# Weighted edge sums of a graph kernel: the first layer in steps of 56 columns, four input tiles, and the carry written as an addition

## The chip, the cores and the metric

The kernel runs on one core of one Trainium2 chip. The metric is device time in microseconds. Lower is better. Three runs of the kernel before gave 11040.89, 11047.85 and 11049.11 us; the median is 11047.85 us.

## The reference

Four graph layers are applied one after another to 12,500 nodes of 32 features, over 200,000 edges. Each layer normalises the nodes, computes something for each edge, sums it over the edges that share a node, and adds the result to the features. The change touches the weighted sums of the first two layers, and is meant to compute the same:

```python
# layer 0: one weight per edge, edges ordered by dst
ex = jnp.exp(e - m[dst])
denom = jax.ops.segment_sum(ex, dst, num_segments=N)
alpha = ex / denom[dst]
out = jax.ops.segment_sum(h[src] * alpha[:, None], dst, num_segments=N)
# layer 1: the same with four heads, edges ordered by src
msg = att[:, :, None] * hp[:, dst, :]
agg = jax.vmap(lambda m: jax.ops.segment_sum(m, src, num_segments=n))(msg)
```

## The kernel before

The edges are held in order of their node, 1568 to a partition on 128 partitions (`EC = 1568`), so 200,704 places with some spare ones at the end. A sum over a node's edges is then a running sum along the row of a partition that is set back to zero at each new node: a scan `s = keep * s + x`, where `keep` is 0 at the first edge of a node and 1 elsewhere. The running sums of all edges go to DRAM, and a later phase gathers the last one of each node.

`weighted_sums` (from L1051) does this. It is called twice: as `ws0` for the first layer (`W = 1`, input rows of 33 numbers from `K.rows0`, output rows of 33 numbers, 32 features and the weight itself) and as `ws1` for the second (`W = HEADS = 4`, input rows of 38, output rows of 132). Both go through the 1568 columns in stages of `CH = SG = 28`, that is 56 stages, written as a loop over groups of `NBUF = 4`. In a stage:

- SyncE loads the input tile `in{k}` (L1072, two tiles in turn), after GpSimd has used the tile two stages before. It also issues the store of a finished tile `row{k}` to DRAM (L1079). Both go through its one queue, in the written order: the load of stage t + 4, then the store of stage t.
- GpSimd multiplies the input by the weights into `acc{j}` (L1106, one instruction per head, each 128 x 896 numbers), turning the order from column-feature to feature-column, and copies the weights behind them (L1108). There are four `acc` tiles. Each has one more column in front than the stage has edges.
- VectorE copies the last column of the stage before into that front column, the carry (L1124), and then runs one scan per head over `acc{j}` (L1129, 33 x 29 = 957 numbers each). The front column of the `keep` tile is zero, so each feature's run starts from its own carry.
- ScalarE writes the widened `keep` tile into PSUM, two in turn, one repetition of the 28 columns per feature (L1140), and turns the finished `acc{j}` back to column-feature order into `row{k}` (L1147, two tiles in turn), once the store that last read this tile has landed. In its order of work the `keep` of stage t + 1 stands ahead of the turning back of stage t.

No planner is at work: each engine runs its list in order and semaphores join them. `s_terms` counts GpSimd's products, `s_acc` the finished scans, `s_row` the turned tiles, `s_out` the stores landed. A phase ends with a barrier of all engines (L79), so the next begins when the last store has landed.

One later phase bears on the prediction. `last_sums` (from L2181, the running sums of the last layer) has stages of 56 columns, four input tiles, two half-width `keep` tiles, and a carry by addition (L2312) ahead of each scan (L2313); its row tile is turned back by GpSimd (L2337) and stored by SyncE (L2214). Its loads are L2208.

Of the kernel before, what the change touches and what calls it, by code (L numbers as in the profile page):

```python
# [19 lines left out]
ALU = mybir.AluOpType  # L20
# [6 lines left out]
P = 128  # L27
N, E, D = 12500, 200000, 32
EC = 1568
# [6 lines left out]
SG = 28  # L36
STAGES = EC // SG
# [4 lines left out]
HEADS = 4  # L42
# [7 lines left out]
def phase(nc, name):  # L50
    return Phase(nc, name)
# [999 lines left out]
def weighted_sums(nc, K, name, O, rows, Win, ex, W, out):  # L1051


    CH, WO, F1, NBUF = SG, W * (D + 1), D + 1, 4
    per = W + 1
    quads = STAGES // NBUF
    with phase(nc, name) as ph:
        inp = [ph.sb(f"in{k}", [P, CH, Win]) for k in range(2)]
        acc = [ph.sb(f"acc{k}", [P, WO, CH + 1]) for k in range(NBUF)]
        row = [ph.sb(f"row{k}", [P, CH, WO]) for k in range(2)]  # L1060
        keep = [ph.ps(f"keep{k}", [P, F1, CH + 1]) for k in range(2)]
        s_in, s_row, s_out = ([ph.sem(f"{x}{k}") for k in range(2)] for x in ("in", "row", "out"))
        s_terms, s_keep, s_acc, s_own, s_z = (ph.sem(x) for x in ("terms", "keep", "acc", "own", "z"))
        with nc.Block() as block:

            @block.sync
            def _(sp):
                def load(i, j):

                    k, t = j % 2, i * NBUF + j  # L1070
                    sp.wait_ge(s_terms, per * t + per)
                    sp.dma_start(inp[k][:].rearrange("p c w -> p (c w)"),  # L1072
                                 rows.rearrange("(p c) -> p c", p=P)[:, bass.ds(t * (CH * Win), CH * Win)]).then_inc(s_in[k], 16)

                def store(i, j):

                    k, t = j % 2, i * NBUF + j
                    sp.wait_ge(s_row[k], i * 2 + j // 2 + 3)
                    sp.dma_start(out[0:EP, :].rearrange("(p c) w -> p (c w)", p=P)[:, bass.ds(t * (CH * WO), CH * WO)],  # L1079
                                 row[k][:].rearrange("p c w -> p (c w)")).then_inc(s_out[k], 16)  # L1080

                for k in range(2):
                    sp.sem_inc(s_out[k], 16)
                for j in range(NBUF):
                    load(0, j)
                with sp.Fori(0, quads - 1) as i:
                    for j in range(NBUF):
                        load(i + 1, j)
                        store(i, j)
                for j in range(NBUF):  # L1090
                    store(quads - 1, j)
                for k in range(2):
                    sp.wait_ge(s_out[k], 16 * (STAGES // 2) + 16)

            @block.gpsimd
            def _(g):
                g.sem_inc(s_terms, 2 * per)
                with g.Fori(0, quads) as i:
                    for j in range(NBUF):
                        k, t = j % 2, i * NBUF + j  # L1100
                        n = i * 2 + j // 2
                        g.wait_ge(s_in[k], 16 * n + 16)
                        g.wait_ge(s_row[k], n + 1)
                        g.wait_ge(s_acc, t + 1)
                        for h in range(W):
                            g.tensor_tensor(acc[j][:, h * D:(h + 1) * D, 1:], inp[k][:, :, 0:D].rearrange("p c d -> p d c"),  # L1106
                                            ex[:, h, bass.ds(t * CH, CH)].unsqueeze(1).to_broadcast([P, D, CH]), ALU.mult).then_inc(s_terms, 1)
                        g.tensor_copy(acc[j][:, W * D:WO, 1:], ex[:, :, bass.ds(t * CH, CH)]).then_inc(s_terms, 1)  # L1108

            @block.vector  # L1110
            def _(v):
                st = Steps(v, s_own)
                v.sem_inc(s_acc, 3)
                for k in range(2):
                    st.did(v.memset(keep[k][:, :, 0], 0.0))
                st.did(v.memset(acc[NBUF - 1][:, :, CH], 0.0))
                st.settle()
                v.sem_inc(s_z, 1)
                with v.Fori(0, quads) as i:
                    st.loop(i, NBUF * (W + 1))  # L1120
                    for j in range(NBUF):
                        k, t = j % 2, i * NBUF + j
                        v.wait_ge(s_terms, per * t + 3 * per)
                        st.did(v.tensor_copy(acc[j][:, :, 0], acc[j - 1][:, :, CH]))  # L1124
                        v.wait_ge(s_keep, t + 1)
                        st.settle()
                        for w in range(W):
                            x = acc[j][:, w * F1:(w + 1) * F1, :].rearrange("p f c -> p (f c)")
                            st.did(v.tensor_tensor_scan(x, keep[k][:].rearrange("p f c -> p (f c)"), x, 0.0, ALU.mult, ALU.add))  # L1129
                        st.settle()  # L1130
                        v.sem_inc(s_acc, 1)  # L1131
                st.end_loop(quads)
                st.step(v.tensor_copy(K.ends[:, 0:WO], acc[NBUF - 1][:, :, CH]))

            @block.scalar
            def _(act):
                def wide_keep(t, k):

                    act.wait_ge(s_acc, t + 2)
                    act.copy(keep[k][:, :, 1:], O.keep[:, bass.ds(t * CH, CH)].unsqueeze(1).to_broadcast([P, F1, CH])).then_inc(s_keep, 1)  # L1140

                def turn_back(i, j):

                    k, t = j % 2, i * NBUF + j
                    act.wait_ge(s_acc, t + 4)
                    act.wait_ge(s_out[k], 16 * (i * 2 + j // 2) + 16)
                    act.copy(row[k][:], acc[j][:, :, 1:].rearrange("p f c -> p c f")).then_inc(s_row[k], 1)  # L1147

                for k in range(2):
                    act.sem_inc(s_row[k], 2)  # L1150
                act.wait_ge(s_z, 1)
                wide_keep(0, 0)
                with act.Fori(0, quads - 1) as i:
                    for j in range(NBUF):
                        wide_keep(i * NBUF + j + 1, (j + 1) % 2)
                        turn_back(i, j)
                for j in range(NBUF):
                    if j + 1 < NBUF:
                        wide_keep((quads - 1) * NBUF + j + 1, (j + 1) % 2)
                    turn_back(quads - 1, j)  # L1160
# [1720 lines left out]
def program(nc, args, out, stop=99):  # L2881
# [15 lines left out]
    with ExitStack() as res:  # L2897
# [60 lines left out]
        with ExitStack() as lay:  # L2958
            def lsb(name, shape, dt=F32):
                return lay.enter_context(nc.sbuf_tensor(name, shape, dt))  # L2960
            vals = lsb("l1_vals", [P, HEADS, EC])
            unpack(nc, K, perm1, D + HEADS + 2, vals[:], K.b1[:], fill_s4, tab4, K.init[:, 0:HEADS])
            carries(nc, K, K.o_s)
            softmax_weights(nc, K, "sm1", K.o_s, vals[:], fill_s4, K.init[:, 0:HEADS], HEADS, 0.2)
            weighted_sums(nc, K, "ws1", K.o_s, flat(perm1), D + HEADS + 2, vals[:], HEADS, rowsS4)
# [57 lines left out]
```

## Time and profile before

| | |
|---|---|
| median of three runs | 11047.85 us |
| the profiled execution's own time | 11074.53 us |
| its span | 11072.6 us |
| busy: TensorE, VectorE, ScalarE, GpSimd | 4389.2, 6424.5, 2789.2, 7904.7 us |
| `ws0`: first load issued, first instruction of the next phase | 2313.17, 2530.03 us |
| `ws1`: first load issued, first instruction of the next phase | 5101.08, 5702.57 us |

The program is a chain of phases with a barrier between each two, so the shares of the whole span say little about any one of them, and each phase has its own bound. The two calls of `weighted_sums` are 217 and 601 us of the 11072.6. Times in the views are microseconds from the start of the span, unless marked ns; "DMA share" is the mean busy share of the core's 16 DMA engines.

### The profile page before, as it was taken

What the parts mean: (1) busy time and instruction counts of PE and PEld (TensorE: products, weight loads), DVE (VectorE), ACT (ScalarE), POOL (GpSimd) and SP (SyncE); (2) the same over time, 40 slices, a digit from 0 to 9 for tenths busy, and PEclk for the clock granted to TensorE, in tenths of its full rate; (3) what the DMA queues carried; (4) which work ended last, traced back from release to release, by engine and by line L of the source; (5) the groups of instructions that cost most, each with busy time, mean ns of one, the idle gap of its engine ahead of it and who ended that gap; (6) DMA issues with size and microseconds to landing.
All of it is one profiled execution on the core that took longest, in us unless ns stands there. A gap on an engine that the chain in (4) does not pass through costs nothing. (4 is left out here: it accounts for less than half of the span.)

```text
span 11072.6 us, 100386 instructions
## 1 busy us (share of the span) xinstructions
PE 4389.2 (40%) x23132; PEld 2373.7 (21%) x23132; DVE 6424.5 (58%) x15258; ACT 2789.2 (25%) x5562; POOL 7904.7 (71%) x7620
## 2 busy tenths in 40 slices
PE   2556772000233333310011999999971111111162
PEld 2445552000222222200011333333320000000031
DVE  7998883063555555528963999999971111111164
ACT  0001220041011111003741666666640000000053
POOL 3777777767677777775977777777757777777716
PEclk9999999999999999999999999999985555555585
DMA  6524443151222222233651222222211111111164
GB/s 246 188 28 92 110 109 55 21 163 50 70 65 63 67 65 63 67 131 125 238 173 30 38 40 39 39 39 41 41 26 31 40 38 38 40 38 38 38 233 153
DMA packets 799429, 887.88 MB, mean 80 GB/s; under 512 B 569978, under 2 KB 682371, under 8 KB 782497
## 3 DMA queue, kind: packets, MB, share of 16 engines
q1 hardware_dynamic: 533552, 500.93, 15.3%
q0 software_dynamic: 231360, 151.58, 7.7%
q10 hardware_dynamic: 34320, 233.60, 5.7%
q14 instruction: 177, 1.45, 0.1%
q8 instruction: 20, 0.33, 0.0%
HBM read 485.01 MB, written 412.47 MB: 81 GB/s over the span
## 5 line engine op out<-in xcount | busy, mean ns | idle before, releaser
L505 POOL DMA_INDIRECT net_g_st<-tab,net_g_ix x1568 | 1661.3, 1059 | 521.7 <-issue 498.3
L505 POOL DMA_INDIRECT sort_g_st<-table_rows,sort_g_ix x1568 | 1482.7, 946 | 635.9 <-issue 509.6
L1245 POOL DMA_INDIRECT perm<-pm_buf,pm_ix x1568 | 1523.8, 972 | 527.0 <-issue 496.8
L505 POOL DMA_INDIRECT z_g_st<-tabB,z_g_ix x1568 | 1516.7, 967 | 512.7 <-issue 498.9
L1485 DVE TENSOR_TENSOR net_pr<-net_pp,net_hk 128x1024 f32<-128x1024 f32 x1176 | 1411.9, 1213 | 193.9 <-PE net_pp L1591 125.4
L452 PE MATMUL pm_rk_look<-pm_rk_run_sb,pm_rk_oh_hi_t 98*128 98x128 f32 x1568 | 571.3, 488 | 1174.0 <-DVE pm_rk_before L409 1158.8
L1888 DVE TENSOR_TENSOR z_g_st<-z_a,z_g_st 128x896 f32<-128x896 f32 x56 | 61.5, 1098 | 1604.2 <-DMA z_g_st<-tabB,z_g_ix 1604.2
L1591 PE MATMUL net_pp<-net_fT,wall 32*128 32x512 f32 x4704 | 898.4, 644 | 32.0 <-DVE net_pr L1485 30.0
L1923 PE MATMUL z_p<-z_g_st,z_one 128*1 128x448 f32 x224 | 175.4, 937 | 1726.2 <-DVEq L1889 1726.2
L1600 PE MATMUL net_py<-net_pr,sel 128*32 128x512 f32 x4704 | 768.3, 614 | 0.7 <-ACT net_o L1741 0.7
L472 ACT COPY pm_rk_run_sb<-run 98x128 f32<-98x128 f32 x784 | 208.7, 266 | 1880.7 <-PE run L449 1546.9
L452 PEld LDWEIGHTS pm_rk_look<-pm_rk_run_sb,pm_rk_oh_hi_t 98*128 98x128 f32 x1568 | 411.1, 323 | 1254.6 <-DVE pm_rk_before L409 1252.9
L1106 POOL TENSOR_TENSOR ws_acc<-ws_in,l_vals 128x896 f32<-128x896 f32 x224 | 564.6, 2557 | 126.8 <-DMA ws_in<-perm 126.8
L452 PE MATMUL sort_rk_look<-sort_rk_run_sb,sort_rk_oh_hi_t 98*128 98x128 f32 x1568 | 565.9, 486 | 92.5 <-DVE sort_rk_before L409 75.8
L1129 DVE TENSOR_TENSOR_SCAN ws_acc<-ws_keep,ws_acc 128x957 f32<-128x957 f32 x280 | 583.9, 2135 | 3.9
L1910 ACT ACTIVATE z_sq<-z_g_st 128x896 f32<-128x896 f32 x56 | 53.2, 950 | 2090.8 <-DVEq L1889 2090.8
L472 ACT COPY sort_rk_run_sb<-run 98x128 f32<-98x128 f32 x784 | 208.6, 266 | 1459.9 <-issue 1010.7
L1147 ACT COPY ws_row<-ws_acc 128x924 f32<-128x924 f32 (+1 forms) x112 | 492.7, 4399 | 221.1 <-DVEq L1131 214.9
L1209 DVE CAST pm_ix<-pos 128x28 int32 (+1 forms) x56 | 10.4, 186 | 829.3 <-DMA pm_in<-fill_d 829.0
L1591 PE MATMUL net_px<-net_fT,wall 32*128 32x512 f32 x784 | 448.8, 652 | 1.9 <-ACT net_fT L1716 1.9
L452 PEld LDWEIGHTS sort_rk_look<-sort_rk_run_sb,sort_rk_oh_hi_t 98*128 98x128 f32 x1568 | 413.5, 324 | 155.6 <-DVE sort_rk_before L409 151.5
L1923 PEld LDWEIGHTS z_p<-z_g_st,z_one 128*1 128x1 f32 x224 | 19.0, 104 | 1851.6 <-DVEq L1889 1782.3
(462 smaller groups left out, 12072.5 us busy)
## 6 DMA issues: line engine op xcount, KB each, us to landing
rowsS<-ws_row SPq DMA_DIRECT2D x56, 1848.0 KB
fill_d<-sort_zero ACTq DMA_DIRECT2D x17, 3136.0 KB
sort_rk_krow<-key_rows ACTq DMA_DIRECT2D x56, 896.0 KB
pm_rk_krow<-key_rows ACTq DMA_DIRECT2D x56, 896.0 KB
unpack_in<-perm SPq DMA_DIRECT2D x8, 3724.0 KB
ws_in<-perm SPq DMA_DIRECT2D x56, 532.0 KB
fill_s<-sort_zero ACTq DMA_DIRECT2D x9, 3136.0 KB
pm_in<-fill_d SPq DMA_DIRECT2D x56, 504.0 KB
```

What stands on the lines that cost most here:

```text
L452: mm = pe.matmul(S.look[j % 2][:], S.oh_hi_t[k][:, j * P:(j + 1) * P], S.run_sb[j % 2][:], start=True, stop=True)
L472: act.copy(S.run_sb[j % 2][:], K.run[:]).then_inc(S.s_copied, 1)
L505: g.indirect_dma_start(S.st[k][:, j, :], None, S.table, bass.IndirectOffsetOnAxis(ap=S.ix[k][:, j:j + 1], axis=0)).then_inc(S.s_rows[k], 16)
L1106: g.tensor_tensor(acc[j][:, h * D:(h + 1) * D, 1:], inp[k][:, :, 0:D].rearrange("p c d -> p d c"), ex[:, h, bass.ds(t * CH, CH)].unsqueeze ...
L1129: st.did(v.tensor_tensor_scan(x, keep[k][:].rearrange("p f c -> p (f c)"), x, 0.0, ALU.mult, ALU.add))
L1147: act.copy(row[k][:], acc[j][:, :, 1:].rearrange("p f c -> p c f")).then_inc(s_row[k], 1)
L1245: g.indirect_dma_start(out, bass.IndirectOffsetOnAxis(ap=ix[k][:, j:j + 1], axis=0), buf[k][:, j, :], None).then_inc(s_put[k], 16)
L1485: v.tensor_tensor(pr[x][j][:], pp[j][:], hk[x][:].unsqueeze(1).to_broadcast([P, 2, BE]), ALU.mult).then_inc(s_pr, 1)
L1591: return pe.matmul(to, wall[32 * g:32 * g + 32, slot, :], fT[x][32 * g:32 * g + 32, :], start=True, stop=True)
L1600: mm = pe.matmul(py[32 * g:32 * g + 32, :], sel[:, n // 4, :], pr[x][j // 2][:, j % 2, :], start=n < 4, stop=n >= 2)
L1888: st.step(v.tensor_tensor(G.st[k][:], a[k][:], G.st[k][:], ALU.add))
L1923: pe.matmul(p1[:], one[:], zf[:, HW * m:HW * m + HW], start=False, stop=False, skip_group_check=True)
```

## The change

With `W = 1` a stage has 56 columns instead of 28 (28 stages in place of 56), so each load, product, row tile and store is twice as large. The `keep` tiles stay about as large as before: they hold 17 features x 57 columns instead of 33 x 29, and the scan of a stage is done in two runs, of 17 and of 16 features, with the same `keep` tile. With `W = 4` a stage keeps its 28 columns, 33 features and one scan per head. In both calls there are four input tiles with a semaphore each instead of two, and SyncE loads a tile once GpSimd has used it four stages before. In both calls the carry is no longer a copy but the sum of the last column of the stage before and a zero read from the front column of the `keep` tile in PSUM, and VectorE waits for the `keep` tile ahead of it instead of after it. SyncE has a no-operation between the wait and the issue of each load.

```diff
-    CH, WO, F1, NBUF = SG, W * (D + 1), D + 1, 4
+    CH, WO, F1, NBUF = SG if W == HEADS else 2 * SG, W * (D + 1), D + 1, 4
     per = W + 1
-    quads = STAGES // NBUF
+    stages = EC // CH
+    quads = stages // NBUF
+    runs = [(w * F1, (w + 1) * F1) for w in range(W)] if W == HEADS else [(0, F1 // 2 + 1), (F1 // 2 + 1, F1)]
+    KF = runs[0][1]
...
-        inp = [ph.sb(f"in{k}", [P, CH, Win]) for k in range(2)]
+        inp = [ph.sb(f"in{j}", [P, CH, Win]) for j in range(NBUF)]
...
-        keep = [ph.ps(f"keep{k}", [P, F1, CH + 1]) for k in range(2)]
+        keep = [ph.ps(f"keep{k}", [P, KF, CH + 1]) for k in range(2)]
...
                     sp.wait_ge(s_terms, per * t + per)
-                    sp.dma_start(inp[k][:].rearrange("p c w -> p (c w)"),
+                    sp.nop(nofuse=True)
+                    sp.dma_start(inp[j][:].rearrange("p c w -> p (c w)"),
...
-                g.sem_inc(s_terms, 2 * per)
+                g.sem_inc(s_terms, NBUF * per)
...
-                        v.wait_ge(s_terms, per * t + 3 * per)
-                        st.did(v.tensor_copy(acc[j][:, :, 0], acc[j - 1][:, :, CH]))
+                        v.wait_ge(s_terms, per * t + (NBUF + 1) * per)
                         v.wait_ge(s_keep, t + 1)
+                        st.did(v.tensor_tensor(acc[j][:, :, 0], acc[j - 1][:, :, CH], keep[k][:, 0, 0:1].to_broadcast([P, WO]), ALU.add))
                         st.settle()
-                        for w in range(W):
-                            x = acc[j][:, w * F1:(w + 1) * F1, :].rearrange("p f c -> p (f c)")
-                            st.did(v.tensor_tensor_scan(x, keep[k][:].rearrange("p f c -> p (f c)"), x, 0.0, ALU.mult, ALU.add))
+                        for f0, f1 in runs:
+                            x = acc[j][:, f0:f1, :].rearrange("p f c -> p (f c)")
+                            st.did(v.tensor_tensor_scan(x, keep[k][:, 0:f1 - f0, :].rearrange("p f c -> p (f c)"), x, 0.0, ALU.mult, ALU.add))
...
-                    act.copy(keep[k][:, :, 1:], O.keep[:, bass.ds(t * CH, CH)].unsqueeze(1).to_broadcast([P, F1, CH])).then_inc(s_keep, 1)
+                    act.copy(keep[k][:, :, 1:], O.keep[:, bass.ds(t * CH, CH)].unsqueeze(1).to_broadcast([P, KF, CH])).then_inc(s_keep, 1)
```

## Rows read from the trace of the kernel before

**Rows 1.** Windows, middle of `ws0`: busy by engine (instructions), TensorE's clock, DMA share, GB/s.

```profile
2340.00:2414.00 74.00, 0.00 (x0) 0.00 (x0) 66.85 (x41) 54.86 (x41) 53.54 (x41) 1.00 0.89 259
```

**Rows 2.** Lines by shape, `ws0`: busy us, mean ns, then idle before and releaser.

```profile
L1129 DVE TENSOR_TENSOR_SCAN ws_acc<-ws_keep,ws_acc 128x957 f32<-128x957 f32 x56 | 120.5, 2152 | 1.9
L1124 DVE COPY ws_acc<-ws_acc 128x33 f32<-128x33 f32 x56 | 64.9, 1158 | 23.9 <-DVE ws_acc L1129 17.5 <-POOL ws_acc L1108 6.3
...
L1147 ACT COPY ws_row<-ws_acc 128x924 f32<-128x924 f32 x56 | 104.6, 1867 | 61.7 <-DVEq L1131 55.6 <-DMA rowsS<-ws_row 6.2
L1140 ACT COPY ws_keep<-keep_d 128x924 f32 x52 | 48.6, 935 | 0.0
...
L1106 POOL TENSOR_TENSOR ws_acc<-ws_in,a 128x896 f32<-128x896 f32 x56 | 141.8, 2532 | 103.0 <-DMA ws_in<-rows 103.0
L1108 POOL COPY ws_acc<-a 128x28 f32 x56 | 11.8, 211 | 0.0
```

**Rows 3.** Waits, `ws0`: us in total, times, longest.

```profile
POOL ws_acc L1106 <- DMA ws_in<-rows: 103.0, 53, 50.4
```

**Rows 4.** Waits of SyncE's queue, `ws0`.

```profile
SPq L1072 <- POOL ws_acc L1108: 129.7, 54, 4.8
```

**Rows 5.** Timeline, start and end of `ws0`: start, duration, work, idle before and releaser.

```profile
2313.17 13.57 SPq L1072 DMA_DIRECT2D ws_in<-rows  x5
...
2317.11 2.52 POOL L1106 TENSOR_TENSOR ws_acc<-ws_in,a 128x896 f32<-128x896 f32 x1 [50.36 <-DMA ws_in<-rows]
...
2319.76 2.52 POOL L1106 TENSOR_TENSOR ws_acc<-ws_in,a 128x896 f32<-128x896 f32 x1
...
2327.02 0.36 SPq L1079 DMA_DIRECT2D rowsS<-ws_row  x1
...
2331.48 1.87 ACT L1147 COPY ws_row<-ws_acc 128x924 f32<-128x924 f32 x1 [0.39 <-DMA rowsS<-ws_row]
...
2519.72 0.21 POOL L1108 COPY ws_acc<-a 128x28 f32 x1
...
2522.24 0.20 DVE L1124 COPY ws_acc<-ws_acc 128x33 f32<-128x33 f32 x1 [0.23 <-DVE ws_acc L1129]
...
2524.72 1.83 ACT L1147 COPY ws_row<-ws_acc 128x924 f32<-128x924 f32 x1 [0.76 <-DVEq L1131]
...
2530.79 1.03 POOL L2385 DMA_INDIRECT n_nr_row<-rowsS,od_mend_i  x1 [10.86 <-POOLq L79]
```

**Rows 6.** Lines by shape, `last_sums`.

```profile
L2313 DVE TENSOR_TENSOR_SCAN r_acc<-r_keep,r_acc 128x912 f32<-128x912 f32 x56 | 115.2, 2057 | 1.9
L2337 POOL COPY r_row<-r_acc 128x1792 f32<-128x1792 f32 x28 | 96.6, 3450 | 99.9 <-DVE r_acc L2313 99.9
...
L2312 DVE TENSOR_TENSOR r_acc<-r_acc,r_keep 128x16 f32<-128x16 f32 x56 | 9.3, 166 | 0.0
```

**Rows 7.** Windows, `last_sums`: its first loads alone, then about one stage of its middle.

```profile
10752.00:10754.00 2.00, 0.00 (x0) 0.00 (x0) 0.00 (x0) 0.00 (x0) 0.00 (x0) 0.50 1.01 423
...
10835.00:10841.00 6.00, 2.15 (x13) 1.75 (x12) 5.70 (x7) 4.27 (x5) 3.24 (x2) 0.53 0.84 308
```

**Rows 8.** Timeline, start of `last_sums`, two of its row copies, and the phase after it.

```profile
10749.41 10.93 SPq L2208 DMA_DIRECT2D r_yi<-yrows  x5
...
10754.55 1.88 ACT L2250 ACTIVATE r_yi<-r_yi,coef 128x1792 f32<-128x1792 f32 x1 [6.94 <-DMA r_yi<-yrows]
...
10837.79 3.45 POOL L2337 COPY r_row<-r_acc 128x1792 f32<-128x1792 f32 x1 [2.76 <-DVE r_acc L2313]
...
10843.59 3.45 POOL L2337 COPY r_row<-r_acc 128x1792 f32<-128x1792 f32 x1 [2.36 <-DVE r_acc L2313]
...
10933.24 1.02 POOL L2385 DMA_INDIRECT fin_nr_row<-rowsS,os_mend_i  x1 [5.30 <-ACTq L2843]
```

**Rows 9.** Timeline, `ws1`: its first stage, one of its middle, its end.

```profile
5105.15 9.97 POOL L1106 TENSOR_TENSOR ws_acc<-ws_in,l_vals 128x896 f32<-128x896 f32 x4 [126.80 <-DMA ws_in<-perm]
...
5412.72 10.08 POOL L1106 TENSOR_TENSOR ws_acc<-ws_in,l_vals 128x896 f32<-128x896 f32 x4
...
5413.68 1.72 DVE L1124 COPY ws_acc<-ws_acc 128x132 f32<-128x132 f32 x1 [0.23 <-DVE ws_acc L1129]
...
5679.15 0.27 POOL L1108 COPY ws_acc<-l_vals 128x112 f32 x1
5680.34 0.29 DVE L1124 COPY ws_acc<-ws_acc 128x132 f32<-128x132 f32 x1 [0.23 <-DVE ws_acc L1129]
```

More of the change, by code:

```diff
@@ L1051, in weighted_sums @@
 def weighted_sums(nc, K, name, O, rows, Win, ex, W, out):
-    CH, WO, F1, NBUF = SG, W * (D + 1), D + 1, 4
+    CH, WO, F1, NBUF = SG if W == HEADS else 2 * SG, W * (D + 1), D + 1, 4
     per = W + 1
-    quads = STAGES // NBUF
+    stages = EC // CH
+    quads = stages // NBUF
+    runs = [(w * F1, (w + 1) * F1) for w in range(W)] if W == HEADS else [(0, F1 // 2 + 1), (F1 // 2 + 1, F1)]
+    KF = runs[0][1]
     with phase(nc, name) as ph:
-        inp = [ph.sb(f"in{k}", [P, CH, Win]) for k in range(2)]
+        inp = [ph.sb(f"in{j}", [P, CH, Win]) for j in range(NBUF)]
         acc = [ph.sb(f"acc{k}", [P, WO, CH + 1]) for k in range(NBUF)]
         row = [ph.sb(f"row{k}", [P, CH, WO]) for k in range(2)]
-        keep = [ph.ps(f"keep{k}", [P, F1, CH + 1]) for k in range(2)]
-        s_in, s_row, s_out = ([ph.sem(f"{x}{k}") for k in range(2)] for x in ("in", "row", "out"))
+        keep = [ph.ps(f"keep{k}", [P, KF, CH + 1]) for k in range(2)]
+        s_row, s_out = ([ph.sem(f"{x}{k}") for k in range(2)] for x in ("row", "out"))
+        s_in = [ph.sem(f"in{j}") for j in range(NBUF)]
         s_terms, s_keep, s_acc, s_own, s_z = (ph.sem(x) for x in ("terms", "keep", "acc", "own", "z"))
@@ L1068, in load @@
                 def load(i, j):
-                    k, t = j % 2, i * NBUF + j
+                    t = i * NBUF + j
                     sp.wait_ge(s_terms, per * t + per)
-                    sp.dma_start(inp[k][:].rearrange("p c w -> p (c w)"),
-                                 rows.rearrange("(p c) -> p c", p=P)[:, bass.ds(t * (CH * Win), CH * Win)]).then_inc(s_in[k], 16)
+                    sp.nop(nofuse=True)
+                    sp.dma_start(inp[j][:].rearrange("p c w -> p (c w)"),
+                                 rows.rearrange("(p c) -> p c", p=P)[:, bass.ds(t * (CH * Win), CH * Win)]).then_inc(s_in[j], 16)
                 def store(i, j):
@@ L1092, in _ @@
                 for k in range(2):
-                    sp.wait_ge(s_out[k], 16 * (STAGES // 2) + 16)
+                    sp.wait_ge(s_out[k], 16 * (stages // 2) + 16)
             @block.gpsimd
             def _(g):
-                g.sem_inc(s_terms, 2 * per)
+                g.sem_inc(s_terms, NBUF * per)
                 with g.Fori(0, quads) as i:
@@ L1101, in _ @@
                         n = i * 2 + j // 2
-                        g.wait_ge(s_in[k], 16 * n + 16)
+                        g.wait_ge(s_in[j], 16 * i + 16)
                         g.wait_ge(s_row[k], n + 1)
@@ L1105, in _ @@
                         for h in range(W):
-                            g.tensor_tensor(acc[j][:, h * D:(h + 1) * D, 1:], inp[k][:, :, 0:D].rearrange("p c d -> p d c"),
+                            g.tensor_tensor(acc[j][:, h * D:(h + 1) * D, 1:], inp[j][:, :, 0:D].rearrange("p c d -> p d c"),
                                             ex[:, h, bass.ds(t * CH, CH)].unsqueeze(1).to_broadcast([P, D, CH]), ALU.mult).then_inc(s_terms, 1)
@@ L1119, in _ @@
                 with v.Fori(0, quads) as i:
-                    st.loop(i, NBUF * (W + 1))
+                    st.loop(i, NBUF * (len(runs) + 1))
                     for j in range(NBUF):
                         k, t = j % 2, i * NBUF + j
-                        v.wait_ge(s_terms, per * t + 3 * per)
-                        st.did(v.tensor_copy(acc[j][:, :, 0], acc[j - 1][:, :, CH]))
+                        v.wait_ge(s_terms, per * t + (NBUF + 1) * per)
                         v.wait_ge(s_keep, t + 1)
+                        st.did(v.tensor_tensor(acc[j][:, :, 0], acc[j - 1][:, :, CH], keep[k][:, 0, 0:1].to_broadcast([P, WO]), ALU.add))
                         st.settle()
-                        for w in range(W):
-                            x = acc[j][:, w * F1:(w + 1) * F1, :].rearrange("p f c -> p (f c)")
-                            st.did(v.tensor_tensor_scan(x, keep[k][:].rearrange("p f c -> p (f c)"), x, 0.0, ALU.mult, ALU.add))
+                        for f0, f1 in runs:
+                            x = acc[j][:, f0:f1, :].rearrange("p f c -> p (f c)")
+                            st.did(v.tensor_tensor_scan(x, keep[k][:, 0:f1 - f0, :].rearrange("p f c -> p (f c)"), x, 0.0, ALU.mult, ALU.add))
                         st.settle()
```

## The prediction, on record before the changed kernel was run

> **What bounds the kernel now.** I read the groups of instructions of the page first, for the lines that the diff touches, and then cut the trace to the two calls. Nothing outside them changes, and each lies between two barriers, so the sum is made for each call alone and added to the program's time.
>
> In `ws0` no compute engine is full. In the window of its middle VectorE is busy 66.85 of 74 us, ScalarE 54.86 and GpSimd 53.54, while the DMA share is 0.89 at 259 GB/s [rows 1]. The 66.85 is not work: the carry copy of 33 numbers takes 1158 ns on average [rows 2], but 0.20 us at the end, where GpSimd has stopped [rows 5]. The waits say who comes last: GpSimd waits 103.0 us for its input, 50.4 of it once, before the phase; 52.6 us fall in the phase [rows 3]. SyncE in turn waits 129.7 us for GpSimd to free an input tile [rows 4]. So the bound is a loop: tile free, load issued, load landed, product. With two tiles a load has one product's time to land and needs more.
>
> GpSimd's products run from 2317.11 to 2519.93 (2519.72 + 0.21) [rows 5]: 202.8 us, or 3.62 us for each of 56 stages. With its input at hand a stage takes 2.65 us (2317.11 to 2319.76) [rows 5]; 56 of these are 148.4, and with the 52.6 of waiting 201.0.
>
> In `ws1` GpSimd has no waits once it has begun: from 5105.15 to 5679.42 it takes 574.3 us, 10.255 us for each of 56 stages [rows 9]. It is the bound there.
>
> **Part by part, `ws0`.** T is the time of one new stage of 56 columns; 28 of them replace the 202.8 us.
>
> *GpSimd.* A stage now is 2.65 us, of which the weight copy accounts for 0.17 to 0.21 [rows 2, 5], so a product takes 2.44 to 2.48 from start to start (the four heads in `ws1` give 9.97 / 4 = 2.49 [rows 9]). The new product is twice as long: at most 2 x 2.48 = 4.96. One start less is saved; a whole copy of 28 numbers takes 0.17 to 0.21, so the saving lies between 0 and 0.2. The copy of 56 numbers is put at 0.2. Together 4.96 to 5.16; I take 5.1.
>
> *DMA.* A load and a store of a new stage are 128 x 56 x 33 x 4 bytes = 0.946 MB each, 1.892 MB together. The nearest row is `last_sums`, whose stages move 0.918 MB each way in packets of 7168 bytes (here 7392): 308 GB/s at a share of 0.84 is 367 GB/s at a full share [rows 7], so 1.892 / 0.367 = 5.16 us. Its first loads alone reach 423 GB/s [rows 7]. The packets of 3696 bytes of the kernel before reach 259 / 0.89 = 291 GB/s [rows 1]; had the size of the packet no effect, T would be 6.5. I take the row of the same size. Four loads are issued before the first product and need no time later, so the mean need is a little below 5.16.
>
> *VectorE.* Scans of 17 x 57 = 969 and 16 x 57 = 912 numbers: 957 took 2152 ns and 912 took 2057 [rows 2, 6], so 2.18 + 2.06 = 4.24. The carry: 16 numbers with the same kind of operands took 166 ns [rows 6], the copy of 33 took 0.20 undisturbed [rows 5]; 0.2. The gap from a scan's end to the carry is 0.23 [rows 5]. Sum 4.7, under 5.1. The carry now waits for `keep` too; behind it on VectorE stand only its own scans, which needed `keep` before as well.
>
> *Does the carry still wait for GpSimd?* The addition in `last_sums` is never held: 166 ns on average over 56 [rows 6], though GpSimd's copy runs 3.45 of every 5.8 us beside it [rows 8]. So I count no hold.
>
> *ScalarE.* `keep` of 17 x 56 = 952 numbers: 924 took 935 ns [rows 2], so 0.96. Turning back 1848 numbers: at most 2 x 1867 = 3.73 [rows 2], less one start; 3.6. Sum 4.6 with gaps. From the end of scan t it needs these 4.6 us to have `keep` of stage t + 2 ready, which VectorE wants T + 0.23 after that moment. This fits while T is above 4.4.
>
> *The row tiles.* There are still two. A tile is filled (3.6), its store issued (about 0.2) and landed before it is filled again, within 2T. A store now takes 4.46 us from issue to release (2327.02 to 2331.48) [rows 5], with loads beside it. Twice the bytes add 0.473 / 0.367 = 1.3, a whole load ahead of it another 1.3: 5.8 to 7.1. So 2T is at least 9.6 to 10.9, T at least 4.8 to 5.45.
>
> *Four input tiles.* The load of stage t + 4 has about three stages (15 us) to land instead of one, so the stall of 52.6 us goes. Late next are GpSimd itself (5.1), the DMA engines (5.16) and the row tiles (up to 5.45), which lie close together. Three bounds near each other are not met at the largest alone; I take T = 5.3, and 28 x 5.3 = 148.4 in place of 202.8: 54.4 us less. The no-operation lies on SyncE, which is idle most of the phase [rows 4]; 28 of them, unhidden, would still be under 2 us.
>
> The rule that speaks against the 5.16 is in the Trainium skill, DMA: Bandwidth & Descriptors, "Where 436 GB/s comes from": between HBM and SBUF the HBM side, about 358 GB/s for a core, is what binds. By it the estimate is 1.892 / 0.358 = 5.29 us a stage, which would make the DMA engines the sole bound; the trace's 423 GB/s for loads alone lies above it.
>
> *Both ends.* At the start the first load is twice as long: 3.94 us from issue to product now (2313.17 to 2317.11) [rows 5], 5.14 in `last_sums` (10749.41 to 10754.55) with four loads queued [rows 8]: +1.2. At the end, from GpSimd's last instruction to the next phase's L2385 it is 10.86 now [rows 5]. After: carry 0.2, scans 4.24, turning back 3.6, gaps 0.1, and from the end of the row to L2385 5.30 as in `last_sums` [rows 8]: 13.4, so +2.6. (For a tile of half the size that last piece is 4.24: 2526.55 to 2530.79 [rows 5].)
>
> `ws0`: -54.4 + 1.2 + 2.6 = -50.6 us.
>
> **`ws1`.** GpSimd's four products take 9.97 us in the first stage, where VectorE has nothing to do, and 10.08 in the middle, where a carry copy ends between two of them [rows 9]. If the copy is all of the 0.11, its going gives 56 x 0.11 = 6.2 us; if it is ScalarE's or DMA's doing, nothing. I take half of it, 3 us. VectorE is late at the end too: the last carry begins 0.92 us after GpSimd's end (5679.42 to 5680.34), released by a scan [rows 9]. Its stage is 10.25 now only because the copy of 1.72 us waits [rows 9]; with 0.3 in its place it has over a microsecond spare, so 0.9 goes. The four input tiles bring nothing, since nothing waits for input; the first load has two more behind it, at most +0.3. `ws1`: -3.6 us.
>
> **Sum.** -50.6 - 3.6 = -54.2 us. The profiled execution of before took 11074.5 us, so 11020 in such an execution; that is 26.7 us above the median of the runs, and by the median 11047.85 - 54.2 = 10993.7, so 10994 us, 0.49% less.
>
> **The rivals.**
>
> *GpSimd alone bounds, T = 5.1.* The loads and stores keep up, as in `last_sums`, where GpSimd never waits for a store [rows 6]. 5.6 us less than the forecast; with all of the gain in `ws1`, 10985. Against it: a DMA share of 5.16 / 5.1 cannot be.
>
> *The DMA engines or the row tiles bound, T = 5.6 to 6.0.* A store stands behind a load, ScalarE is late with the tile, and `keep` behind it. For it: the share reaches only 0.84 to 0.89 in both stretches [rows 1, 7]; at 0.88, T is 5.16 / 0.88 = 5.86. 28 x (5.86 - 5.3) = 15.7 more: 11010. Against it: there the queue ran empty, and a deeper one would not.
>
> *Larger packets bring nothing.* 291 GB/s stays: T = 6.5, 33.6 us more, 11027. Against it the 367 of [rows 7].
>
> *The carry is held all the same.* Then it begins when a product of 5 us ends, and VectorE's 4.7 us still fit in T. GpSimd may be held 0.2 us a stage in turn: 28 x 0.2 = 5.6 us, 56 x 0.05 in `ws1` not gained: about 11002. The Trainium skill, SBUF — State Buffer, "Who interferes with whom", has VectorE and GpSimd exclude each other where a VectorE instruction has both inputs in SBUF; the zero in PSUM leaves one, and by that rule this rival falls.
>
> *Slower: stores behind the prefetch.* With four tiles up to four loads can stand in the one queue ahead of a store. Then a store takes about 2 us and its own 3, and four loads at 0.946 / 0.423 = 2.2 each: 13.9 us, and T = (3.8 + 13.9) / 2 = 8.8, so 246.4 in place of 202.8, +43.8 us in all with both ends and `ws1`, and 11092. It decides against the change from T = 7.24 on (28 T = 202.8 - 3.8 + 3.6). Against it: SyncE's list alternates one load, one store, and such a backlog needs DMA engines that lag for good, at 5.16 of 8.8 us of work.
>
> **How the numbers follow.** Forecast T near 5.3: 0.48, its own range 10989 to 11000. GpSimd alone: 0.19. DMA or row tiles: 0.17. Packets: 0.05. Carry held: 0.07. Stores behind loads: 0.02. What none of these foresees: 0.02. Low end: T = 5.05 and 6 us in `ws1`, 10984. High end: past the second rival, T = 6.1, 11016; above it lie the packets, the slow case and a little of the rest. About 0.2% (22 us) is what a measurement of this kernel can tell from no change. Faster by more than that holds for T under 6.45, in all cases but half of the packets, the slow case and the rest: 0.93. Within 0.2%: 0.04. Slower: 0.03.
>
> **What would show it.** In `ws0`: 28 products of 4.9 us on L1106, starting 5.1 to 5.5 apart, and waits of GpSimd for its input that are near zero after the first (waits show the four tiles right or wrong). A DMA share of 0.93 or more at about 355 GB/s; a share under 0.9 with ScalarE waiting for `rowsS<-ws_row` is the row tiles. The carry at about 0.2 us instead of 1158 ns, and 0.3 instead of 1.7 in `ws1`; stages in `ws1` of 10.17 to 10.22 us. The forecast is wrong if GpSimd still waits for loads, if a product takes much over 5 us, or if the time of another phase moves.

## The result, and the profile after

The changed kernel takes 10989.44 us, the median of five runs (10982.71 to 10991.12), against 11047.85 us before (11039.33 to 11053.14): 58.4 us less. The ratio is 0.9946, with a 95% interval from 0.9934 to 0.9957. The forecast was 10994, with a range from 10984 to 11016.

Cut at the same two places as before (first load to the next phase's first instruction), the first call went from 216.9 to 158.0 us (2311.26 to 2469.28), the second from 601.5 to 598.1. That is 62.2 us. The profiled execution fell by 83.4 us, from 11074.5 to 10991.1; the other 21 us lie in phases whose code is the same, mostly those of gathers. Whether any of them belongs to the change is not shown: the profiled execution of before was itself 26.7 us above the median of its runs. So the experiments are read by these two phases and not by total times. Where a kernel was traced twice, they repeat within 0.4 us.

Lines by shape of the first call, changed kernel (busy us, mean ns, idle before and releaser):

```profile
L1134 DVE TENSOR_TENSOR_SCAN ws_acc<-ws_keep,ws_acc 128x969 f32<-128x969 f32 x28 | 60.9, 2177 | 1.2 <-DVE ws_acc L1130 0.3
L1134 DVE TENSOR_TENSOR_SCAN ws_acc<-ws_keep,ws_acc 128x912 f32<-128x912 f32 x28 | 56.9, 2032 | 0.0
L1130 DVE TENSOR_TENSOR ws_acc<-ws_acc,ws_keep 128x33 f32<-128x33 f32 x28 | 6.1, 217 | 26.9 <-POOL ws_acc L1113 25.6 <-ACT ws_keep L1145 1.4
...
L1152 ACT COPY ws_row<-ws_acc 128x1848 f32<-128x1848 f32 x28 | 100.1, 3577 | 29.0 <-DVEq L1136 21.2 <-DMA rowsS<-ws_row 7.5
L1145 ACT COPY ws_keep<-keep_d 128x952 f32 x24 | 22.9, 956 | 0.0
...
L1111 POOL TENSOR_TENSOR ws_acc<-ws_in,a 128x1792 f32<-128x1792 f32 x28 | 137.2, 4901 | 51.4 <-DMA ws_in<-rows 51.4
L1113 POOL COPY ws_acc<-a 128x56 f32 x28 | 6.9, 245 | 0.0
```

They answer to [rows 2]. The carry is 217 ns and no longer 1158. GpSimd's idle time has shrunk from 103.0 to the 51.4 us ahead of the phase. The waits of the first call say the same, and that the row tiles were close (us, times, longest), where [rows 3] stood:

```profile
POOL ws_acc L1111 <- DMA ws_in<-rows: 51.4, 1, 51.4
DVE ws_acc L1130 <- POOL ws_acc L1113: 25.6, 26, 9.9
...
ACT ws_row L1152 <- DMA rowsS<-ws_row: 7.5, 8, 1.7
```

Two windows of the first call (busy by engine, TensorE's clock, DMA share, GB/s), against [rows 1]: GpSimd has no gap, and the DMA engines move 349 to 368 GB/s in place of 259.

```profile
2325.00:2400.00 75.00, 0.00 (x0) 0.00 (x0) 64.90 (x46) 65.99 (x30) 75.00 (x31) 1.00 0.92 349
2400.00:2450.00 50.00, 0.00 (x0) 0.00 (x0) 43.23 (x31) 44.22 (x21) 50.00 (x21) 1.00 0.94 368
```

The timeline of the changed kernel: start and end of the first call (with [rows 5]), then the first stage, a later one and the end of the second (with [rows 9]):

```profile
2311.26 10.52 SPq L1077 DMA_DIRECT2D ws_in<-rows  x5
...
2316.19 4.86 POOL L1111 TENSOR_TENSOR ws_acc<-ws_in,a 128x1792 f32<-128x1792 f32 x1 [51.37 <-DMA ws_in<-rows]
...
2456.40 0.27 POOL L1113 COPY ws_acc<-a 128x56 f32 x1
...
2470.03 1.02 POOL L2390 DMA_INDIRECT n_nr_row<-rowsS,od_mend_i  x1 [13.36 <-POOLq L79]
...
5041.56 9.97 POOL L1111 TENSOR_TENSOR ws_acc<-ws_in,l_vals 128x896 f32<-128x896 f32 x4 [127.78 <-DMA ws_in<-perm]
...
5061.88 10.01 POOL L1111 TENSOR_TENSOR ws_acc<-ws_in,l_vals 128x896 f32<-128x896 f32 x4
5062.03 0.40 DVE L1130 TENSOR_TENSOR ws_acc<-ws_acc,ws_keep 128x132 f32<-128x132 f32 x1 [1.45 <-POOL ws_acc L1113]
...
5612.44 0.44 POOL L1113 COPY ws_acc<-l_vals 128x112 f32 x1
...
5613.00 0.39 DVE L1130 TENSOR_TENSOR ws_acc<-ws_acc,ws_keep 128x132 f32<-128x132 f32 x1 [1.49 <-POOL ws_acc L1113]
```

The 28 stages of the first call run from 2316.19 to 2456.67, so T = 140.5 / 28 = 5.02 us. From issue to first product it is 4.93 us, from GpSimd's end to L2390 13.36. In the second call GpSimd works from 5041.56 to 5612.88, 10.20 us a stage.

### The profile page after: what moved, and what is told of

Its sections match the earlier page's. It is cut to its first block and busy times, and to the rows that moved or that the text cites. A ratio compares the mean times of both kernels' runs of the same rounds, so it can differ in the third digit from the quotient of the medians.

```text
span 10989.4 us, 99714 instructions
## 1 busy us (share of the span) xinstructions
PE 4389.7 (40%) x23132; PEld 2376.0 (22%) x23132; DVE 6293.5 (57%) x15230; ACT 2758.5 (25%) x5506; POOL 7870.3 (72%) x7564
## 5 line engine op out<-in xcount | busy, mean ns | idle before, releaser
L1134 DVE TENSOR_TENSOR_SCAN ws_acc<-ws_keep,ws_acc 128x957 f32<-128x957 f32 (+2 forms) x280 | 578.9, 2126 | 3.2 <-DVE ws_acc L1130 0.3
L1152 ACT COPY ws_row<-ws_acc 128x3696 f32<-128x3696 f32 (+1 forms) x84 | 488.3, 5814 | 185.3 <-DVEq L1136 177.5
L452 PEld LDWEIGHTS sort_rk_look<-sort_rk_run_sb,sort_rk_oh_hi_t 98*128 98x128 f32 x1568 | 413.7, 324 | 156.0 <-DVE sort_rk_before L409 153.4
```

The lines of the kernel that those rows point to most:

```text
L452: mm = pe.matmul(S.look[j % 2][:], S.oh_hi_t[k][:, j * P:(j + 1) * P], S.run_sb[j % 2][:], start=True, stop=True)
L1134: st.did(v.tensor_tensor_scan(x, keep[k][:, 0:f1 - f0, :].rearrange("p f c -> p (f c)"), x, 0.0, ALU.mult, ALU.add))
```

## The experiments

Each is a version of one of the two kernels, told by its edit. A version that was timed once is read by its phases only.

**One part alone: four input tiles on the kernel before** (with the no-operation ahead of each load)

```diff
-        inp = [ph.sb(f"in{k}", [P, CH, Win]) for k in range(2)]
+        inp = [ph.sb(f"in{j}", [P, CH, Win]) for j in range(NBUF)]
...
-                g.sem_inc(s_terms, 2 * per)
+                g.sem_inc(s_terms, NBUF * per)
```

> The kernel before with one part alone: four input tiles. 28 columns and the carry as a copy stay. The first call's phase (first load to the next phase's first instruction) took 216.9 us before and 158.0 with the whole change. Theory A (packets of 3696 bytes limit the DMA engines to 259 / 0.89 = 291 GB/s): a stage of 28 columns needs 0.946 MB / 0.291 = 3.25 us against GpSimd's 2.65, so the products take 56 x 3.3 = 185 and the phase about 199 us, GpSimd still waiting some 35 us for loads, DMA share near 1. Theory B (the DMA engines were never the limit, only the missing tiles): a stage takes 2.65 to 2.7 us, the phase 163 to 166 us, and GpSimd waits for no load after the first; then the step to 56 columns is worth only some 5 to 8 us. Second call: 601.5 us as before within 1, under both.

Measured: first call 189.8 us, second 601.2. Between the theories: 27 us of the 59 come from the tiles alone, yet GpSimd still waits 76.0 - 50.1 = 26 us for loads at only 288 GB/s over the call. Waits of its engines and of SyncE's queue in the first call:

```profile
POOL ws_acc L1108 <- DMA ws_in<-rows: 76.0, 39, 50.1
...
SPq L1081 <- ACT ws_row L1149: 111.5, 56, 6.2
SPq L1073 <- POOL ws_acc L1110: 4.5, 1, 4.5
```

SyncE no longer waits for GpSimd to free a tile ([rows 4]: 129.7 us, now 4.5). It stands at its stores, and each load is issued behind one.

**Two input tiles again, in the changed kernel**

```diff
-        inp = [ph.sb(f"in{j}", [P, CH, Win]) for j in range(NBUF)]
+        inp = [ph.sb(f"in{k}", [P, CH, Win]) for k in range(2)]
...
-                g.sem_inc(s_terms, NBUF * per)
+                g.sem_inc(s_terms, 2 * per)
```

> The changed kernel with two input tiles again; 56 columns, half-width keep and the addition stay. Theory A (a load has one product of 4.9 us to land, and needs longer with a store beside it): a load of 0.946 MB takes 2 + 2.6 us alone and up to 2.6 more behind a store, so it lands 4.6 to 7.1 us after it is issued; with 5.9 the pair of stages takes 5.0 + 0.2 + 5.9 = 11.1, T = 5.55, and the phase 158.0 + 28 x 0.53 = 173 us, with some 15 us of GpSimd waiting. Theory B (the size of the transfer alone mattered and two tiles are enough): phase 158 to 160 us, no waits. Second call 598.1 us within 1 under both, since nothing waits for its input.

Measured: first call 201.5 us, second 597.8. The kind was right and the size a miss: the tiles are worth 43.5 us here, not 15. Its waits and three rows of its timeline:

```profile
POOL ws_acc L1111 <- DMA ws_in<-rows: 92.3, 25, 51.5
ACT ws_row L1152 <- DMA rowsS<-ws_row: 58.8, 24, 4.7
```

```profile
2402.58 0.34 SPq L1077 DMA_DIRECT2D ws_in<-rows  x1
...
2404.48 4.88 POOL L1111 TENSOR_TENSOR ws_acc<-ws_in,a 128x1792 f32<-128x1792 f32 x1 [2.11 <-DMA ws_in<-rows]
...
2411.04 4.89 POOL L1111 TENSOR_TENSOR ws_acc<-ws_in,a 128x1792 f32<-128x1792 f32 x1 [1.51 <-DMA ws_in<-rows]
```

The load of 2402.58 feeds the product of 2411.04, 8.46 us later, where I had put 5.9. Loads and stores are late together, at 267 GB/s and a share of 0.85 over the call.

**The carry as a copy again**

```diff
-                        st.did(v.tensor_tensor(acc[j][:, :, 0], acc[j - 1][:, :, CH], keep[k][:, 0, 0:1].to_broadcast([P, WO]), ALU.add))
+                        st.did(v.tensor_copy(acc[j][:, :, 0], acc[j - 1][:, :, CH]))
```

> The changed kernel with the carry as a copy again, in both calls; all else stays. Theory A (the copy is held until GpSimd's running product ends, but VectorE has room): the copy of the first call takes 0.3 to 4.7 us in place of 0.22, T stays at 5.02 since 4.12 + 0.2 + 0.25 us of VectorE's work fit behind a product's end, phase 158 to 161 us; in the second call a stage goes from 10.20 back to 10.25, 3 us more, and VectorE is 0.9 late at the end: phase 602 us. Theory B (a product of 4.9 us holds VectorE so long that scans, turning back and with them GpSimd are late): T of 5.5 and more, phase above 171 us, with GpSimd waiting for VectorE or ScalarE.

Measured: first call 165.6 us, second 601.4. In the second call this is theory A, and all 3.3 us of that call's gain are the carry. In the first call it costs 7.6, above theory A's 3 and far under theory B's 13. Timeline of its start and end:

```profile
2319.00 4.85 POOL L1111 TENSOR_TENSOR ws_acc<-ws_in,a 128x1792 f32<-128x1792 f32 x1
2319.15 4.75 DVE L1130 COPY ws_acc<-ws_acc 128x33 f32<-128x33 f32 x1 [10.86 <-POOL ws_acc L1113]
...
2474.45 1.02 POOL L2390 DMA_INDIRECT n_nr_row<-rowsS,od_mend_i  x1 [17.58 <-POOLq L79]
```

The first copy is held for a whole product, 4.75 us, and VectorE, which has 0.3 us to spare in a stage, never makes that up, since the copies behind it are held too (19.1 us for all 28, so 0.53 us each for the other 27): at the end it is one product late (17.58 us against 13.36). The other 3.4 are 2.4 in the products' 142.9 us and 1.0 in the first load; the last lies ahead of the first carry, so it is not the copy's doing, and what the copy costs here is nearer 6.6.

**The zero of the addition in SBUF**

```diff
+        zero = ph.sb("zero", [P, 1])
...
-                        st.did(v.tensor_tensor(acc[j][:, :, 0], acc[j - 1][:, :, CH], keep[k][:, 0, 0:1].to_broadcast([P, WO]), ALU.add))
+                        st.did(v.tensor_tensor(acc[j][:, :, 0], acc[j - 1][:, :, CH], zero[:, 0:1].to_broadcast([P, WO]), ALU.add))
```

> The changed kernel with the zero of the addition read from SBUF instead of PSUM, so that the carry has two inputs in SBUF. By the rule of the Trainium skill (SBUF - State Buffer, Who interferes with whom) it is then held by a running product like the copy: mean of L1130 in the first call 0.5 us and more instead of 0.217, in the second 1 to 1.8 us instead of 0.40. The rival, that an addition is never held: 0.22 and 0.40 as now. Phases: the first within 2 us of 158.0 under both; the second 598 if never held, 600 to 602 if held.

Measured: first call 163.4 us, a miss (within 2 us of 158.0 was expected), second 602.2. Its carries, by shape:

```profile
L1132 DVE TENSOR_TENSOR ws_acc<-ws_acc,ws_zero 128x33 f32<-128x33 f32 x28 | 18.1, 646 | 20.6 <-DVE ws_acc L1136 10.9 <-POOL ws_acc L1114 9.7
```

```profile
L1132 DVE TENSOR_TENSOR ws_acc<-ws_acc,ws_zero 128x132 f32<-128x132 f32 x56 | 84.3, 1506 | 38.9 <-DVE ws_acc L1136 24.5 <-POOL ws_acc L1114 14.4
```

646 and 1506 ns, where the zero in PSUM gives 217 and 402 and the copy 683 and 1527. From GpSimd's end to the next phase's first gather it is 17.6 us, as with the copy. It is not the addition that frees the carry but the operand in PSUM. By the rule of the Trainium skill (SBUF — State Buffer, "Who interferes with whom") that both inputs in SBUF bring VectorE and GpSimd into each other's way, the trace agrees.

**What the DMA engines need by themselves**, with 56 and with 28 columns. Both leave out, in the first call, the scans and the products and turning back of 24 of the 32 features, so their output is not the sums. Loads and stores are whole. From the edits; the first line is that of the version with 28 columns alone:

```diff
+    CH, WO, F1, NBUF = SG, W * (D + 1), D + 1, 4
...
+        NR = NBUF if W == 1 else 2
+        row = [ph.sb(f"row{k}", [P, CH, WO]) for k in range(NR)]
...
+                            DD = 8 if W == 1 else D
+                            g.tensor_tensor(acc[j][:, (h + 1) * D - DD:(h + 1) * D, 1:], inp[j][:, :, D - DD:D].rearrange("p c d -> p d c"),
...
+                        for f0, f1 in (runs if W > 1 else []):
...
+                    act.copy(row[k][:, :, (24 if W == 1 else 0):], acc[j][:, (24 if W == 1 else 0):, 1:].rearrange("p f c -> p c f")).then_inc(s_row[k], 1)
```

> Measures the disputed cost by itself: what a stage of 56 columns costs in DMA when nothing else bounds it. The changed kernel, its first call with all loads and stores in full, but GpSimd multiplies and ScalarE turns back only the last 8 of 32 features (and the weight), VectorE leaves the scans out, and there are four row tiles, so that no engine works more than about 2 us a stage. What it leaves out changes the output. Theory A, the step of the prediction (a full DMA share carries 308 / 0.84 = 367 GB/s at this packet size): a stage takes 5.16 us, 28 stages 144 us, longer than the 140.5 us that the changed kernel's products took with all its work. Theory B (share and bytes are not proportional, and a queue that never runs empty moves more in the same share): 1.892 MB at 385 to 430 GB/s, a stage of 4.4 to 4.9 us, 123 to 137 us, so that GpSimd alone bounds the changed kernel.

> The same with stages of 28 columns (packets of 3696 bytes, 56 stages of 0.946 MB), the other arm of the packet question; it leaves out the same work. Theory A (259 / 0.89 = 291 GB/s at this packet size): 3.25 us a stage, 182 us. Theory B (the rate belongs to the depth of the queue, not to the packet): 53 MB at the same 385 to 430 GB/s as with 56 columns, 2.2 to 2.5 us a stage. Between them: the kernel with four tiles and 28 columns moved 288 GB/s and its GpSimd still waited 26 us for loads, so about 300 GB/s, 3.15 us a stage, 176 us, would say that packets and depth both count.

Measured: first calls of 140.3 and 140.7 us, 16.2 and 8.5 of them ahead of the first product, since tiles are cleared first. A window of the middle of each, 56 columns first:

```profile
2340.00:2430.00 90.00, 0.00 (x0) 0.00 (x0) 4.28 (x20) 37.82 (x40) 30.48 (x40) 1.00 1.01 422
```

```profile
2330.00:2430.00 100.00, 0.00 (x0) 0.00 (x0) 9.26 (x44) 47.71 (x86) 39.37 (x86) 1.00 1.03 411
```

Theory B, at both sizes. Loads and stores together run at 422 GB/s, 1.892 / 0.422 = 4.48 us a stage of 56, and packets of half the size at 411, 2.30 us a stage of 28. Half the size costs 3%. The estimate by the 358 GB/s of the Trainium skill (DMA: Bandwidth & Descriptors, "Where 436 GB/s comes from") was 5.29 us a stage of 56; the trace disagrees, and the measurement decides.

**28 columns again, everything else as changed**, then with SyncE's stores one stage later in its list:

```diff
-    CH, WO, F1, NBUF = SG if W == HEADS else 2 * SG, W * (D + 1), D + 1, 4
+    CH, WO, F1, NBUF = SG, W * (D + 1), D + 1, 4
-    runs = [(w * F1, (w + 1) * F1) for w in range(W)] if W == HEADS else [(0, F1 // 2 + 1), (F1 // 2 + 1, F1)]
+    runs = [(w * F1, (w + 1) * F1) for w in range(W)]
```

```diff
-                        load(i + 1, j)
-                        store(i, j)
+                        load(i + 2, j)
+                        if j:
+                            store(i + 1, j - 1)
+                        else:
+                            store(i, NBUF - 1)
```

> The changed kernel with stages of 28 columns in the first call and one scan of 957 a stage: the step to 56 columns alone taken back; four input tiles and the addition stay. The kernel before with four tiles alone took 3.14 us a stage (phase 189.9), and its loads were issued 0.68 us behind a store each time, so SyncE stood at the store of an earlier stage while a tile was free. Theory B2 (a load of stage t + 4 waits in SyncE's list for the turning back of stage t - 1, and that waits for a held carry): with the addition the turning back ends about 5 us behind its product instead of 6 to 7.5, the load lands 4.65 us later, at 9.8 of 4 x 2.65 = 10.6, so GpSimd's waits of 26 us mostly go: 2.65 to 2.75 a stage, phase 163 to 170. Theory A2 (the size of the transfers or packets): 189 as without the addition, less at most 3. If B2, the step to 56 columns was worth 5 to 12 us of the 58.8, not 32.

> The same with SyncE's list changed in addition: the store of a stage stands one stage later, behind the next load, so a load no longer waits for the turning back of the stage just before. Theory B2: whatever GpSimd still waited for loads in the run with 28 columns goes, 2.65 us a stage, phase 163 to 165 us. If the waits of the run with 28 columns stay, the list was not their cause. Stores are one stage later, so ScalarE may wait for row tiles a little more.

Measured: 177.8 and 179.3 us. The step to 56 columns is worth 19.8 us, so neither theory had it. Taken in this order, the three parts of the change make 27.0 us (four tiles), 12.0 (the addition, 189.8 to 177.8) and 19.8. The reason for the waits for loads was right: 58.5 - 50.4 = 8 us are left with the addition and none with the later stores. But nothing is gained by that, since another bound had been behind them. Waits of the first call, then ScalarE's lines, of the run with later stores:

```profile
POOL ws_acc L1119 <- DMA ws_in<-rows: 51.2, 1, 51.2
DVE ws_acc L1138 <- ACT ws_keep L1153: 31.4, 54, 1.0
ACT ws_row L1160 <- DMA rowsS<-ws_row: 13.0, 31, 1.1
POOL ws_acc L1119 <- DVEq L1144: 12.1, 31, 0.6
```

```profile
L1160 ACT COPY ws_row<-ws_acc 128x924 f32<-128x924 f32 x56 | 106.0, 1893 | 23.2 <-DMA rowsS<-ws_row 13.0 <-DVEq L1144 8.9
L1153 ACT COPY ws_keep<-keep_d 128x924 f32 x52 | 48.7, 936 | 0.0
```

The bound behind is ScalarE: 1.89 + 0.94 = 2.83 us for 28 columns against GpSimd's 2.65, and 13.0 us of waiting for row tiles on top. VectorE waits for `keep` in 54 of 56 stages, and GpSimd for VectorE. A `keep` tile of half the features serves 56 columns with one copy of 956 ns where 28 columns took one of 935: that halves its cost, 26 us of ScalarE's work over the call, and puts ScalarE back under GpSimd. No run has 56 columns without it, so how much of the 19.8 us is its own is argued from these lines and not shown.

**A step further: the weight copy on ScalarE**, and the same with four row tiles in the first call (the `row` line of the runs for the DMA engines):

```diff
-                        g.tensor_copy(acc[j][:, W * D:WO, 1:], ex[:, :, bass.ds(t * CH, CH)]).then_inc(s_terms, 1)
...
+                    act.wait_ge(s_row[k], i * 2 + jj // 2 + 1)
+                    act.copy(acc[j][:, W * D:WO, 1:], ex[:, :, bass.ds(t * CH, CH)]).then_inc(s_keep, 1)
```

> A further step on the changed kernel: the weight copy (L1113) goes from GpSimd to ScalarE, behind the keep tile of the same stage, in both calls. If GpSimd alone bounds both calls, its stage falls by what the copy takes from start to start: 10.20 to 9.97 us in the second call, 56 x 0.24 = 13 us less (phase 598.1 to 585), and 5.02 to 4.83 in the first, 5 us less (158.0 to 153); together 18 us, about 10971. Rival, ScalarE: in the first call it then works 0.96 + 0.3 + 3.58 = 4.84 us of 4.83 and still waits for stores, so the first call stays at 158 or gets longer, and only the 13 us of the second are left, about 10976. Rival, another bound in the second call (VectorE 8.28 + 0.40 + 0.5, ScalarE 6.93 + 0.95 + 0.3): none is near 9.97.

> The same with four row tiles in the first call, so that ScalarE never waits for a store. If the stores are what keeps ScalarE over 4.83 us there, the first call falls to about 153 us where the two-tile version stays higher, and the total to about 10971. If GpSimd alone bounds both, it equals the two-tile version within 1 us.

Measured: the second call is 585.6 and 585.9 us, as expected with GpSimd as its bound. The first call is 158.1 with two row tiles and 153.5 with four, as the rival on ScalarE had it. With two tiles its waits are:

```profile
DVE ws_acc L1129 <- ACT ws_acc L1147: 11.8, 15, 1.7
ACT ws_row L1154 <- DMA rowsS<-ws_row: 9.0, 9, 1.6
```

with four, both are gone. A window of the middle with four row tiles, all the work in place:

```profile
2400.00:2450.00 50.00, 0.00 (x0) 0.00 (x0) 44.70 (x32) 47.73 (x31) 50.00 (x11) 1.00 1.01 389
```

In total 10983.76 us (ratio 0.9938, 0.9924 to 0.9952) and 10979.77 (0.9936, 0.9922 to 0.9950), both above the 10971 that was expected.

Then the changed kernel and the version with four row tiles were timed on one chip, five runs each:

> The changed kernel once more, beside the version with the weight copy on ScalarE and four row tiles, so that the two are timed on the same chip: phases 158.0 and 598.1 us, a ratio to the kernel before of 0.9946 within its interval.

> The weight copy on ScalarE with four row tiles again, for the comparison with the changed kernel on one chip: phases 153.5 and 585.9 us as in its first run, 16.7 us less than the changed kernel in the two calls, so a median 17 us below it if nothing else moves; 10 us if the rest of the program scatters as it did in the first runs.

Measured: the phases repeat, 158.0 and 598.0 us for the changed kernel, 153.4 and 585.5 for the further one, 17.0 us less. The totals do not show it: 11010.96 us (ratio 0.9939, 0.9925 to 0.9953) and 11015.04 (0.9941, 0.9927 to 0.9955), with runs scattered over 36 and 46 us. Not all that hides it is scatter. The first call begins at 2310.5 in the trace of the changed kernel and at 2319.4 in that of the further one, because the gathers of a sort ahead of it take longer, though their code is the same:

```profile
L505 POOL DMA_INDIRECT sort_g_st<-table_rows,sort_g_ix x1568 | 1479.7, 944 | 636.5 <-issue 509.1
L505 POOL DMA_INDIRECT sort_g_st<-table_rows,sort_g_ix x1568 | 1491.4, 951 | 633.4 <-issue 506.1
```

All three traces with the weight copy on ScalarE have 951 to 955 ns a gather there, all eleven others 944 to 946. So 8.9 of the 17.0 us are given back in a phase that was not touched; why, stays open. The further version is faster in the two calls, and whether the program is, is not shown.

## Why the prediction came out as it did

The total came out 4.6 us under the forecast and inside its range. Part of that is luck: the two calls gained 62.2 us where 54.2 were forecast, and the medians differ by 58.4.

- *The loop of the input tiles was the bound before, and four tiles end it*: right. GpSimd's waits in the phase went from 52.6 us to none, and undoing this part costs the most, 43.5 us.
- *GpSimd, 5.1 us a stage*: 5.02. Product and copy took 4.90 and 0.245 us.
- *DMA, 5.16 us a stage*: wrong, and this is the step that failed. With light engines a stage needs 4.48, and with all the work in place 389 GB/s went through in the run with four row tiles, at 4.85 us a stage. The 367 GB/s came from dividing the rate of a window by its share [rows 7], which took the share for a measure of capacity. The runs show the same packets at 267 / 0.85 = 314 with two input tiles (over the call), at 349 / 0.92 = 379 in the changed kernel, at 389 / 1.01 = 385 with four row tiles as well, and at 422 / 1.01 = 418 with light engines. The figure grows as more transfers are kept ahead; whether the last step is due to that or to the lighter engines, no run separates. For packets of 3696 bytes the same division gave 291 [rows 1], and 411 was measured. The trace of before held a warning, inside the window of [rows 7]:

```profile
10836.00:10838.00 2.00, 0.64 (x4) 0.24 (x2) 1.76 (x2) 0.83 (x2) 0.21 (x1) 0.50 1.01 405
10838.00:10840.00 2.00, 0.00 (x0) 0.00 (x0) 1.97 (x4) 2.00 (x2) 2.00 (x1) 0.50 1.01 308
```

  At one and the same share of 1.01 the rate is 405 and then 308 GB/s.
- *T = 5.3*: followed from that. With the DMA engines at 4.48 there were no two near bounds, and the rival "GpSimd alone bounds" is what happened; I had given it 0.19 and argued against it with the wrong share. 28 x 0.28 = 7.9 us are the whole difference between -50.6 and -58.8 in the first call, bar 0.2 at the start. The rivals of a longer T (share of 0.88, packets without effect at 6.5) rested on the same division. The sign that was named for it, a share of 0.93 at about 355 GB/s, nearly appeared (0.92 at 349) although GpSimd was the bound, so it could not tell the two apart; GpSimd without a gap did.
- *ScalarE, 4.6 us a stage*: right in size, but what it meant was missed. The prediction set it against the new T alone. At 28 columns the same sum gives 2.83 us against GpSimd's 2.65, and with it the first call stopped at 178 us.
- *Row tiles, T at least 4.8 to 5.45*: ScalarE waited 7.5 us in 8 stages, behind which GpSimd lost nothing. In the further step it did matter: 4.95 us a stage with two row tiles, 4.85 with four.
- *The carry is not held*: right, 217 and 402 ns (0.2 and 0.3 forecast), and the run with the zero in SBUF shows why: both inputs there, and it is held (646 and 1506).
- *Both ends*: 4.93 us for the first load (5.14 forecast), 13.36 at the end (13.4).
- *The second call, -3.6 us*: -3.4. The runs put it all on the carry: 601.2 and 601.4 us with the copy, whatever the tiles, 597.8 with the addition and two tiles. GpSimd's 574.3 us became 571.3, the 3 us forecast. But 3 was half of 6.2, taken between all and nothing without a reason for the half, so this figure is luck. The delay of the last carry behind GpSimd went from 0.92 to 0.12 us, near the 0.9 that was to go.

## What to carry to other kernels

A DMA rate divided by the DMA share is not what the engines can do: in loops that starve their own queue it came out 13 to 29% too low here (367 for 422, 291 for 411). A run that takes the other work away gives the price of the transfers. When one bound goes, write down every engine's work per stage at the old shape too: here the step to larger stages paid, by the lines, through an auxiliary tile (`keep`) at half width and not through the size of the transfers, at which GpSimd no longer waited for loads even with 28 columns. A small operation of VectorE beside a busy GpSimd is best given an operand in PSUM, as here; and if its own engine has little to spare, being held even once costs that much at the end of the phase.

## What had not been expected of the hardware

The same gathers, by the same code, took 951 to 955 ns in every trace of the versions with one copy moved to ScalarE in a later phase, and 944 to 946 in every other. So a change elsewhere in the program moved this phase, and did so each time.

Load and store together ran at 411 to 422 GB/s over 90 us and more, as fast as the loads alone of [rows 7] at 423, and half the packet size cost only 3%. With two tiles a load of the same size took 8.46 us from issue to use, and the rate was 267 GB/s. And the recorded duration of a GpSimd instruction can change without its pace: the weight copy of the second call is 388 ns on average in the changed kernel's trace and 266 in its repetition, at 598.1 and 598.0 us for the call.
